# Unused products on TensorE and moved vector work in the last iterations of a fused attention and gene layer

**Profiler page.** How to read it: one execution, slowest core, us unless ns; L and a number is a source line. 1 busy time by engine, 2 the same in 40 slices (tenths; PEclk the granted TensorE clock), 3 DMA queues, 4 the chain that set the end, 5 groups by cost and what they waited for, 6 DMA issues and landing times. The chain is left out here.

```text
span 520.6 us, 10802 instructions
## 1 busy us (share of the span) xinstructions
PE 429.7 (83%) x3744; PEld 276.6 (53%) x3744; DVE 400.8 (77%) x648; ACT 279.2 (54%) x418; POOL 263.0 (51%) x263
## 2 busy tenths in 40 slices
PE   1553777978899998999999999999989899787824
PEld 0352454545566565566666666666656566464423
DVE  5678044397889898889898989898988988878770
ACT  3425636364656666565656565656565657444220
POOL 1343726373566656475757575757575748010111
PEclk9965788989999999999999999999999999999765
DMA  6946062616172626252525252525252514111000
GB/s 213 295 99 122 13 122 33 122 22 112 34 123 53 122 54 122 52 101 72 102 71 102 70 102 70 104 69 102 72 102 52 99 46 87 39 42 19 21 21 21
DMA packets 115552, 42.92 MB, mean 82 GB/s; under 512 B 106928, under 2 KB 108992, under 8 KB 115520
## 3 DMA queue, kind: packets, MB, share of 16 engines
q1 hardware_dynamic: 114560, 41.45, 36.9%
q10 hardware_dynamic: 960, 1.05, 0.6%
HBM read 12.86 MB, written 4.19 MB: 33 GB/s over the span
## 5 line engine op out<-in xcount | busy, mean ns | idle before, releaser
L1081 PE MATMUL gene<-wcT_h,yT 128*128 128x512 f16 x256 | 83.5, 389 | 2.1 <-DMA yT<-y_hl 2.1
L915 DVE MAX8 top<-stage_b 128x8 f32<-128x1024 f32 x64 | 78.4, 1226 | 7.0 <-ACT stage_b L628 3.4
L923 DVE MATCH_REPLACE8 stage_b<-top,stage_b 128x1024 f32<-128x1024 f32 x64 | 77.5, 1211 | 0.2
L432 POOL TENSOR_TENSOR rstd<-var,minus_half 128x1 f32<-128x1 f32 x16 | 8.8, 549 | 94.0 <-DVE var L887 94.0
L392 POOL TENSOR_TENSOR x_hl<-xn,x_hl 128x512 f16<-128x512 f32 x16 | 19.5, 1219 | 71.3 <-issue 35.4
L403 POOL TENSOR_TENSOR stage_b<-stage_b,cos_t 128x512 f32<-128x512 f32 x32 | 40.8, 1275 | 18.7 <-issue 9.7
L1081 PE MATMUL gene<-wcT_l,yT 128*128 128x512 f16 x128 | 49.7, 388 | 0.0
L628 ACT ACTIVATE stage_b<-gene 128x512 f32<-128x512 f32 x32 | 18.9, 590 | 50.5 <-PE gene L1081 50.4
L404 POOL TENSOR_TENSOR stage_b<-stage_b,sin_t 128x512 f32<-128x512 f32 x32 | 44.5, 1389 | 0.0
L1191 PE MATMUL dense<-stage_a,v_ext 128*32 128x128 f32 x1024 | 40.8, 289 | 2.7 <-ACT stage_a L590 2.6
L848 DVE TENSOR_REDUCE row_max<-score_a 128x8 f32<-128x1024 f32 x32 | 39.0, 1219 | 5.1 <-PE score_a L1150 4.8
(11 more groups left out here) (158 smaller groups left out, 1027.3 us busy)
## 6 DMA issues: line engine op xcount, KB each, us to landing
x_ring<-x_dram SPq DMA_DIRECT2D x16, 256.0 KB, 3.4
out_dram<-x_ring SPq DMA_DIRECT2D x16, 256.0 KB, 2.1
ctx_sb<-ctx_dram SPq DMA_DIRECT2D x16, 128.0 KB, 2.1
stage_a<-L_ffn_Wc_dram SPq DMA_DIRECT2D x1, 2048.0 KB, 8.7
stage_b<-L_xattn_Wq_dram ACTq DMA_DIRECT2D x1, 1024.0 KB, 5.7
stage_b<-L_xattn_Wkv_dram SPq DMA_DIRECT2D x1, 1024.0 KB, 9.0
stage_b<-L_xattn_Wout_dram SPq DMA_DIRECT2D x1, 1024.0 KB, 12.0
genes_sb<-L_ffn_genes_dram SPq DMA_DIRECT2D x2, 256.0 KB, 4.9
```

Source lines behind the costliest of these rows:

```text
L915: nc.vector.max(top[:, 8 * n:8 * n + 8], logit if n == 0 else rest).then_inc(s_top[n], 1)
L923: nc.vector.match_replace(rest, top[:, 8 * n:8 * n + 8], logit if n == 0 else rest, REMOVED).then_inc(s_rem[n], 1)
L1081: last = nc.tensor.matmul(out, lhs(k), rhs(k), start=(n == 0), stop=(n == steps - 1))
```

**Old kernel.**

- median of three runs: 521.72 us
- the profiled execution: 522.47 us
- its span in the trace: 520.6 us
- mean granted TensorE clock: 0.933 of full
- PE, DVE, ACT, POOL busy: 83%, 77%, 54%, 51%

**Task.**

```python
# cross attention: 32 heads of 16, rotary positions, context of 128 rows for each tile
q = rope(layernorm(x) @ Wq); k, v = split(ctx @ Wkv); k = rope(k)
x = x + softmax(q @ k.T * scale) @ v @ Wout + bout
# gene layer: 1024 genes, the 32 largest logits of a token are kept
xn = rms_norm(layernorm(x)) * norm_w
logits = xn @ Wc.T / max(temperature, 0.1)
top_vals, top_idx = top_k(logits, 32)
expressed = softmax(top_vals) @ genes[top_idx]            # 64 values
x = x + tanh(expressed @ Wd.T) * xn * (expressed @ Wu.T) * scale
```

**Modification.** TensorE gets products whose results nothing reads (`keep_busy`, 512 columns each, into the bank `score_a`): in iteration 20 (t7 is tile 13) 7, 6 and 6 of them, in iteration 21 7, 4 and 33, in iteration 22 5 and 3, at the places that the diff shows. For tile 15 alone, the product of tanh and tile and the last sum are done by VectorE instead of GpSimd. In iteration 20, VectorE makes the low part of tile 15 ahead of tile 14's first search instead of after its second.

```diff
--- before.py
+++ after.py
@@ -453,7 +453,7 @@
                     rope_sum(t3, 0)
                     split_lo(t3, 1)
                     add_bout(t3)
-                if t7 is not None:
+                if t7 is not None and not last_tile(t7):
                     gate(t7)
                 if later(t3):
                     split_lo(t3, 0)
@@ -945,6 +945,14 @@
                 dve.wait_ge(s_eT_h, t + 1)
                 nc.vector.tensor_tensor(eT_hl[GD:2 * GD], gene[GD:2 * GD, 0:P],
                                         eT_hl[GD:2 * GD].bitcast(f32), ALU.subtract).then_inc(s_eT_l, 1)
+
+            def last_gate(t):
+                dve.wait_ge(s_tanh, t + 1)
+                nc.vector.tensor_tensor(down[:], down[:], yn_of(t), ALU.mult).then_inc(s_t1, 1)
+
+            def last_finish(t):
+                dve.wait_ge(s_t2, t + 1)
+                nc.vector.tensor_tensor(slot(t), slot(t), down[:], ALU.add).then_inc(s_y, 1)
 
             def combine(t):
 
@@ -1013,11 +1021,13 @@
                     norm2_shift(t5)
                 if later(t2, 1):
                     norm1_stats(t2)
+                if last_tile(t5):
+                    y_lo(t5)
                 if t6 is not None:
                     find_top(t6, 0)
                     remove_top(t6, 0)
                     find_top(t6, 1)
-                if t5 is not None:
+                if t5 is not None and not last_tile(t5):
                     y_lo(t5)
                 if t7 is not None:
                     e_lo(t7)
@@ -1027,8 +1037,12 @@
                     remove_top(t6, 2)
                 if t4 is not None:
                     normalise(t4)
+                if last_tile(t7):
+                    last_gate(t7)
                 if t7 is not None:
                     combine(t7)
+                if last_tile(t7):
+                    last_finish(t7)
                 if t6 is not None:
                     find_top(t6, 3)
 
@@ -1243,6 +1257,12 @@
                                             start=(g == 0), stop=(g == GK - 1))
                 last.then_inc(s_eT, 1)
 
+            def keep_busy(n):
+
+                pe.wait_ge(s_ex[3], TILES)
+                for _ in range(n):
+                    nc.tensor.matmul(score_a[:, 0:512], xT[:, 0:P], wq_h[:, 0], start=True, stop=True)
+
             def down_up(t, n):
                 pe.wait_ge(s_eT_h, t + 1)
                 pe.wait_ge(s_eT_l, t + 1)
@@ -1279,6 +1299,12 @@
                 if t4 is not None:
                     scoresT(t4, 0)
                     scoresT(t4, 1)
+                if isinstance(t7, int) and t7 == TILES - 3:
+                    keep_busy(7)
+                if isinstance(t7, int) and t7 == TILES - 2:
+                    keep_busy(7)
+                if last_tile(t7):
+                    keep_busy(5)
                 if t7 is not None:
                     express(t7)
                 if t4 is not None:
@@ -1286,6 +1312,12 @@
                     values(t4, 0)
                     scoresT(t4, 3)
                     values(t4, 1)
+                if isinstance(t7, int) and t7 == TILES - 3:
+                    keep_busy(6)
+                if isinstance(t7, int) and t7 == TILES - 2:
+                    keep_busy(4)
+                if last_tile(t7):
+                    keep_busy(3)
                 if t7 is not None:
                     down_up(t7, 0)
                 if t4 is not None:
@@ -1312,6 +1346,8 @@
                     scores(t3, 2)
                 if later(t2):
                     transpose_ctx(t2)
+                if last_tile(t6):
+                    keep_busy(33)
                 if t6 is not None:
                     transpose_w(t6, 0)
                 if t3 is not None:
```

**After the run.** The kernel needs nearly the same time, 0.46% less.

The changed kernel takes 519.28 us (median of 22 runs), against 521.74 us for the kernel before (22 runs beside them): a ratio of 0.9954 with a 95% interval of 0.9938 to 0.9970, that is 1.6 to 3.2 us less. A second set of runs of the same changed kernel gave 0.9946 (0.9924 to 0.9968). The profiled execution has a span of 518.2 us and a mean granted clock of 0.957, against 520.6 us and 0.933.

What follows compares the result with a forecast made beforehand. The prediction took one chain to bind the draining last 46 us: each tile's selection on VectorE, then transposes, gene product and gate. Terms -0.2, +0.8, -3.1, +0.3 and -1.2 sum to -3.4 us, giving 518.3 us, range 516.0 to 520.8.

Steps and rivals of the forecast that it cites:

- TensorE waits most of the time in the last 46 us: Pipeline drain: TensorE mostly waits, its granted clock 0.61 and 0.73 around tile 15's logits, 0.50 from 500 us on.
- VectorE's wait would move from before tile 15's selection to before tile 14's: Iteration 20: the 2.81 us wait moves to the front; tile 14's selection starts at about 477.8 us, not 474.45.
- tile 15's logits would start at about 484.5 and end near 489.7 us: Iteration 20: logits at full clock, behind tile 13's later down product and six unused products, 2.6 us for twelve.
- a gain of 0.2 us: Iteration 20: tile 15's selection on VectorE starts at 491.0 us, not 491.20: -0.2 us.
- the second group of seven unused products would delay the gene product of tile 14: Iteration 21: gene product at 493.6 us, not 492.55; the split of its result holds VectorE up: +0.8 us.
- Tile 15's tail: Transposes, gene and down products at full clock -3.1 us; five unused products +0.3; gate and last sum on VectorE -1.2.
- the 33 unused products end just under the end of tile 15's mask: Before tile 15's transposes: 7.1 us, about 497.4 to 504.5, just under the mask's end at 505.2 us.
- the way to slower that the forecast named: Clock falls despite fillers; the 33 take 14.2 us, hold transposes back 7.2 us: about 527.7 us; slower by over 1% 0.07.

**Why the prediction was right, and where it was off.**

The forecast was 518.3 us, 3.4 us less; measured were 2.4 us less (519.28 us against 521.74 us; ratio 0.9954, interval 0.9938 to 0.9970), inside the range of 516.0 to 520.8 us and within 1%, as held likeliest. That it came so near is in part luck, as the errors of its terms cancel (below).

The main cause of the gain is TensorE's clock in the last tile's tail. The unused products, whose results nothing reads, keep the granted clock full (1.00, where it was 0.50 in most of that stretch), and from tile 15's transposes to the end of the last sum the kernel takes 8.40 us instead of 12.80 and 12.16 us in two profiles of the kernel before. Without any unused product, and all else as changed, the ratio is 1.0001 (0.9979 to 1.0022) and that stretch takes 11.44 us. Of the 4.40 us in the first pair of profiles the clock made 3.04 us and the two operations moved to VectorE (the product of tanh and tile, called the gate, and the last sum) 1.36 us. In the same profiles the unused products cost 1.06 us ahead of that stretch, so that the drain is 1.98 us shorter with them than without (40.32 against 42.30 us). With only the group of 33 unused products ahead of tile 15's transposes left out, the ratio is 0.9988 (0.9964 to 1.0012) and the stretch takes 10.13 us: the 33 are worth 1.73 us there. In that profile the clock was back for the gene product, behind five unused products; that these and the three after them make the rest of the gain is argued, as no run left them out alone.

The main cause of the gain being so small is the third part of the change, the early low part of tile 15. With it alone put back in its old place, after tile 14's second search, the kernel takes 514.78 us, ratio 0.9865 (0.9827 to 0.9902), and tile 15's selection (the search for its 32 largest logits on VectorE) starts 14.76 us after the copy of tile 14's logits instead of 18.4 us. The low part (what the fp16 copy of the normalised tile leaves over) needs tile 15's fp16 copy, for which VectorE waits 3.33 us, while the logits of tile 14 lie ready; all of tile 14's selection moves behind it, and so does tile 13's small split, on which TensorE waits 2.56 us. In the kernel before, VectorE waited for slow logits ahead of tile 15's selection anyway, 2.81 us in one profile and 1.48 in the other, so the move could hide some or all of what it costs: without any unused product, with the move, the selection starts 17.48 us after the copy, against 17.55 and 16.22 us before. With the clock held and the low part in its old place that wait is gone; with the move it is spent ahead of tile 14's selection instead. The move alone, in the kernel before, was not run.

Point by point. Where times are put on the scale of the first profile of the kernel before, they are counted from the start of the copy of tile 14's logits, at 473.65 us there and at 475.38 us in the changed kernel:

- That TensorE waits most of the time in the last 46 us was misread: there it works 24.0 of 46.15 us in the kernel before. It is true of the last 23.8 us, of which it works 7.8.
- That VectorE's wait would move from before tile 15's selection to before tile 14's: right. The selection of tile 14 starts 4.11 us after the copy of its logits, as forecast (477.8 against 473.65 us, 4.15).
- That tile 15's logits would start at about 484.5 and end near 489.7 us, so that tile 15's selection could start at 491.0 us, a gain of 0.2 us: this step failed. On the scale of the first profile the logits started at 485.9 us and ended at 491.3, and the selection started at 492.1 us, 0.9 us later than before instead of 0.2 sooner. TensorE idles 2.56 us ahead of tile 13's down products. The clock had fallen to half there in both profiles of the changed kernel: the first product shows 0.76 us instead of 0.47, and the six unused products behind took 1.89 us instead of 1.3, and delayed the logits. The forecast had these products at full clock without giving a reason. The unused products of the iteration stand around that wait and do not fill it.
- That the second group of seven unused products would delay the gene product of tile 14 and with it the selection of tile 15, +0.8 us: the mechanism was right, the size depends on where the selection stands. It was 0.26 us in the changed kernel, whose selection starts late itself, and 0.62 us with the low part in its old place (13.83 us against 13.21).
- Tile 15's tail, forecast at full clock: transposes 1.06 us forecast and 1.09 measured, gene product 2.02 and 1.80, the end of the down products 0.74 and 0.74, the five unused products 0.3 us too long for the copy they cover and 0.31, gate and last sum on VectorE -1.2 and -1.36 us. Together -4.0 forecast and -4.40 measured.
- That the 33 unused products end just under the end of tile 15's mask and do not hold up the transposes behind it: right. They took 7.30 us for a forecast of 7.1, and the transposes followed the mask by 0.04 us in the chain. The forecast put the mask's end at 505.2 us, where its own terms give 505.0 (504.41 - 0.2 + 0.8); on the same scale it came at 505.5. That they would run at half clock and hold the transposes back, the way to slower that the forecast named, did not happen.
- The sum: against the first profile of the kernel before, the three parts are +0.9, +0.26 and -4.40 us, together -3.24 for a forecast of -3.4. That is partly luck: the selection came 1.1 us later than forecast, while the second delay was 0.5 us smaller and the tail 0.4 us better.
- The timed gain is smaller, 2.4 us. The sum took one profile of the kernel before for its usual drain, and a second one took 41.59 us instead of 43.56, with more of the drain at full clock. Against the mean of the two, 42.6 us, the changed kernel's 40.3 us is 2.3 us less. Two profiles that lie 2 us apart don't fix that mean, so this agrees with the timed gain and doesn't prove it. In 29 timed runs of the kernel before the mean granted clock was 0.923 to 0.945, in 18 of them 0.938 or more; the two profiles had 0.933 and 0.929, so that the drain of the more common executions may not have been seen.

The Trainium skill, "TensorE: Matmul & The Clock Gate", Part 1, says that the window in which the chip watches TensorE's activity runs freely and isn't started by the kernel, so that the same kernel shows a different number of slow products from run to run. The traces here agree that the number differs: tile 15's logits took 8.21 us in one execution of the kernel before and 6.88 us in another, and tile 13's first down product, with the same instructions ahead and after 2.55 or 2.56 us of idle time, took 0.76 us in two executions and 0.47 us in two others. Where such a window stood in any of them, no trace shows.

The Trainium skill, "GPSIMD Engine Reference", section 3.1, has VectorE 1.96 times as fast for an addition of two fp32 operands with N=2048. Here, with 512 elements in a partition, the product and the sum took 0.69 us each on VectorE and 1.26 us on GpSimd, 1.8 times. That is 1.14 us of the 1.36, and the remaining 0.22 us is left to the shorter hand-over.

**What to carry to other kernels.**

When a kernel drains and TensorE's granted clock falls in the waits, products that nobody reads can hold its clock for the few real ones at the end; they pay where they fit inside a wait, and count as work where another instruction waits behind them. Parts of a change that were right against the old bound must be tried again once another part has removed that bound: a move that only shifts a wait costs less while the wait exists (the selection started at 17.48 us with the move and without unused products, against 17.55 and 16.22 us before), and its full price when the wait is gone (some 18.4 against 14.76 us). Judge a drain of some 40 us by more than one profile, counted from a common event, since its clock differs between executions of the same kernel.

**What the runs showed of the hardware.**

After 7.5 us without a single product the clock can come back within the work of one tile. With the group of 33 unused products left out it was half for the eight transposes and five unused products of tile 15 (0.52 from 505.5 to 509.3 us) and full for the gene product right behind. In the kernel before, where a copy and a split leave gaps between the same steps, it was half from the transposes to the last down product in one execution, and back for the down products (0.47 us instead of 0.77) in another.

A clock that falls in a short wait slows all the TensorE work up to its return, unused products too: tile 13's down products took 1.85 us up to the next product instead of 1.02, and the six unused products behind them 1.9 us instead of 1.3. Whether that place has the full clock was not the same in all executions: half in two and full in two, with the same instructions ahead and 2.55 or 2.56 us of idle time.
